# A router's expert blocks and dense units on one core: units in four of five beats, accumulations half a beat sooner

### What does this kernel compute?

```python
x = x + attention(layernorm(x))           # q, k = elu(.) + 1; causal sum of k v^T; out @ Wo.T + bo
xf = layernorm(x)
scores = softmax(xf @ gate_w.T)
topk_w, topk_i = top_k(scores, 2)         # weights divided by their sum
comb = (one_hot(topk_i, 8) * topk_w[..., None]).sum(axis=1)
h = silu(einsum('nd,edh->neh', xf, up_w) + up_b)
ye = einsum('neh,ehd->ned', h, down_w) + down_b
y = einsum('ned,ne->nd', ye, comb)
out = x + y + silu(xf @ sh_up_w + sh_up_b) @ sh_down_w + sh_down_b
```

### What was edited?

The units of the last tile stand in four of every five beats, where they stood in each, so that they end in slot 44 (was 42). ADD of block k comes at the end of beat k + 2, behind UP of block k + 2 and TX of block k + 3, where it came in the first half of beat k + 3; the list ends one beat sooner for it.

```diff
 def beats_of_slot(s):
-    last = NB + 2
+    last = NB + 1
@@ first_half(k)
     if k + 1 < NB:
         out.append(("META", k + 1))
-    if 0 <= k - 3 < NB:
-        out.append(("ADD", k - 3))
     if 0 <= k - 2 < NB:
         out.append(("DN", k - 2))
@@ second_half(k)
     if k + 1 < NB:
         out.append(("TX", k + 1))
+    if 0 <= k - 2 < NB:
+        out.append(("ADD", k - 2))
     return out
@@
 def units(n, half):
-    step = 2 * (n - FIRST_UNIT_SLOT) + half // 2
+    beat = 2 * (n - FIRST_UNIT_SLOT) + half // 2
+    if beat % 5 == 4:
+        return []
+    step = beat - beat // 5
     if half % 2 == 0:
         return [("DZ", step)] if 0 <= step < UNITS else []
     return [("DY", step - 1)] if 0 <= step - 1 < UNITS else []
```

### Where does the old version spend its time?

The page is one execution under the profiler, slowest core; times in us unless marked ns, Lnnn a source line. Parts: engine busy times, 40 slices in busy tenths (PEclk is TensorE's granted clock), DMA queues, the critical chain, the costliest instruction groups (busy, mean ns, idle before and its releaser), DMA issues.

```text
span 633.8 us, 15363 instructions
## 1 busy us (share of the span) xinstructions
PE 537.2 (85%) x5108; PEld 482.8 (76%) x5108; DVE 429.4 (68%) x1386; ACT 326.2 (51%) x754; POOL 331.2 (52%) x375
## 2 busy tenths in 40 slices
PE   2778888689689998999899989998987788999960
PEld 2667767578578887888789878987876688999950
DVE  4476668566966877687778967896688546555530
ACT  3666664546446455645565546555533454555530
POOL 2053352841565367746765577556756754445431
PEclk9999899799989989998999999999999889999995
DMA  5112212210131324332332233322323333333222
GB/s 185 34 44 84 67 36 67 101 36 18 60 101 27 69 60 94 52 69 54 78 71 64 48 85 70 63 56 70 68 35 101 61 59 51 51 69 52 43 43 25
DMA packets 27196, 39.96 MB, mean 63 GB/s; under 512 B 3968, under 2 KB 20352, under 8 KB 27104
## 3 DMA queue, kind: packets, MB, share of 16 engines
q0 software_dynamic: 14784, 24.11, 19.4%
q1 hardware_dynamic: 12304, 14.72, 7.4%
q10 hardware_dynamic: 32, 0.13, 0.1%
HBM read 19.05 MB, written 20.04 MB: 62 GB/s over the span
## 4 chain that ended last, share of the span: by engine, by line
PE 28%; DVE 7%; issue 5%; DMA 5%; POOL 3%; ACT 2%; POOLq 0%; DVEq 0%; ACTq 0%
PE ps L567 6%; PE ps L569 6%; PE ps L568 6%; DMA out<-late,tok_of 4%; POOL out L552 1%; DVE work L1038 1%; PE ps L640 1%; PE ps L588 1%; PE ps L776 1%; POOL h_lo L518 1%; PE ps L766 1%; PE ps L757 1%; POOL late L540 1%; PE ps L778 1%; DMA late<-xs_rows,block_row 1%
## 5 line engine op out<-in xcount | busy, mean ns | idle before, releaser
L552 POOL DMA_INDIRECT out<-late,tok_of x63 | 100.3, 1593 | 77.5 <-DVE w_of L1275 35.3
L1038 DVE TENSOR_TENSOR work<-ps,cst 128x512 f32<-128x512 f32 x128 | 81.6, 679 | 0.0
L540 POOL DMA_INDIRECT late<-xs_rows,block_row x63 | 63.8, 1013 | 29.0 <-issue 23.6
L486 POOL TENSOR_TENSOR rstd<-var,minus_half 128x2 f32<-128x2 f32 x16 | 12.1, 758 | 105.4 <-DVE var L1017 105.4
L528 POOL DMA_INDIRECT xs_rows<-rows,row_at x56 | 55.6, 992 | 15.9 <-issue 14.2
L953 ACT ACTIVATE late<-ps,w_of 128x256 f32<-128x256 f32 x63 | 29.7, 471 | 55.0 <-PE ps L569 52.3
L864 ACT ACTIVATE o_slot<-ps 128x512 f32<-128x512 f32 x32 | 19.1, 598 | 49.6 <-PE ps L640 49.6
L504 POOL TENSOR_TENSOR rstd<-var,minus_half 128x1 f32<-128x1 f32 x32 | 22.2, 692 | 40.1 <-DVE var L1071 40.0
L1292 DVE TENSOR_TENSOR hbT_lo<-ps,hbT_hi 128x256 fp32r<-128x256 f32 x63 | 26.7, 424 | 19.5 <-ACT hbT_hi L946 18.3
L567 PE MATMUL ps<-dn_hi,hbT_hi 128*128 x126 | 36.4, 289 | 2.2 <-DVE hbT_lo L1292 2.1
L1284 DVE SCALAR_TENSOR_TENSOR late<-late,ps 128x256 f32<-128x256 f32 x63 | 26.1, 415 | 17.6 <-ACT late L941 17.4
(11 more groups left out here) (246 smaller groups left out, 2045.3 us busy)
## 6 DMA issues: line engine op xcount, KB each, us to landing
x_in<-in_x SPq DMA_DIRECT2D x16, 256.0 KB, 2.8
out<-x SPq DMA_DIRECT2D x16, 256.0 KB, 2.3
late<-in_w_up SPq DMA_DIRECT2D x9, 256.0 KB, 2.8
late<-in_w_down SPq DMA_DIRECT2D x9, 256.0 KB, 3.3
late<-in_w_att SPq DMA_DIRECT2D x4, 256.0 KB, 4.9
late<-xs_rows,block_row POOLq DMA_INDIRECT x63, 2.8
out<-late,tok_of POOLq DMA_INDIRECT x63
xs_rows<-rows,row_at POOLq DMA_INDIRECT x56
```

Of the source, the lines that this page charges most:

```text
L540: pool.indirect_dma_start(xs[k % XS_RING].bitcast(I32), None, xs_rows, bass.IndirectOffsetOnAxis(block_row[:, k:k + 1], 0)).then_inc(gathe ...
L552: pool.indirect_dma_start(out, bass.IndirectOffsetOnAxis(tok_of[:, k:k + 1].bitcast(U32), 0), y[k % Y_RING], None, compute_op=ALU.add).the ...
L1038: dve.tensor_tensor(work[:, k % 4, :, :], bank(a)[:, :].rearrange("p (j n) -> p j n", j=4), causal.unsqueeze(1).to_broadcast([P, 4, P]), A ...
```

### How fast was the old version?

| | before |
|---|---|
| time, median of 3 | 638.38 us |
| profiled execution | 635.6 us |
| its span | 633.8 us |
| TensorE (PE) busy | 537.2 us, 85% |
| VectorE (DVE) busy | 429.4 us, 68% |
| ScalarE (ACT) busy | 326.2 us, 51% |
| GpSimd (POOL) busy | 331.2 us, 52% |
| accumulating DMAs (L552) | 63, GpSimd busy 1593 ns at each |

### What was expected?

The prediction took the kernel's end to be bound by GpSimd's accumulations, each waiting for the one before to land, 4.71 us apart. A shorter queue gave 638.4 - 5.2 = 633.2 us, range 630.5 to 635.8.

### What happened to the run time?

The kernel now needs 2.3% more time.

| | before | changed |
|---|---|---|
| time, median of 4 | 638.12 us (634.82 to 639.36) | 651.55 us (649.05 to 657.88) |
| ratio to before | | 1.0234, 95% interval 1.0151 to 1.0316 |
| profiled execution | 635.6 us | 650.86 us |
| its span | 633.8 us | 649.0 us |
| mean granted TensorE clock | 0.964 | 0.943 |

The changed kernel is slower by 2.3% (by the ratio; the medians are 13.4 us apart). It has the same number of instructions (15363), and yet, in the two profiled executions, TensorE is busy for 10.5 us more and idle for 4.7 us more. So the fall from 0.964 to 0.943 is somewhat larger than the usual one; the changed kernel's four executions had 0.932 to 0.943.

A forecast was written before the change was run, and what follows sets the result against it.

The forecast's parts named there:

- The earlier place of the accumulation matters little.: At the kernel's end, GpSimd runs ahead and starts an accumulation 0.79 us after its result is emptied; no gain counted.
- The strongest way to the other side: 0.25 us lost in each of some 41 beats, 643 us: Attention stages: GpSimd stands at accumulations whose product is being made, delaying later pieces; 10 us lost; slower: chance 0.05.
- It also moves gathers behind accumulations, but they are fetched three beats ahead.: GpSimd's order: gathers come behind accumulations, but are fetched three beats ahead; no loss counted.
- The change removes no work; TensorE's total stays, so it should end near 614.: TensorE's end: same work in total, so its last matmul should again end near 614 us.
- The queue at the end, 5.7 us less, 5.2 after a deduction.: Kernel's end: unit-free beats spread out, so last accumulation starts 5.2 us after TensorE's end, against 10.9; 0.5 deducted.

### Why was the prediction wrong?

**The main cause.** The change made the kernel slower because its accumulations (the indirect DMAs by which GpSimd adds a block's rows to the output), half a beat sooner, came to stand ahead of GpSimd's short pieces in the attention slots, above all ahead of the power and the shift of the second layer norm. With the accumulations alone put back and the dense units left in four of five beats, the kernel took 630.4 us, faster than before (ratio 0.9886, 0.9842 to 0.9930). With the accumulations sooner and the units in every beat it took 656.6 us (1.0306, 1.0252 to 1.0361). The two parts together measured 651.6 us against 638.1. So the prediction of 633.2 us had summed the good part and left the bad one out of its sum. Beside the new places of the units, the earlier accumulations cost 651.6 - 630.4 = 21.2 us.

**How the delay reaches the clock.** In a slot that scatters a tile's rows GpSimd delivers the layer norm's factors 2.0 us late; ScalarE, in order, waits for them with a finished product behind it; TensorE waits for that product's PSUM bank (7.5 us in all, 0.9 before). At the tile looked at closely, the one scattered in slot 23, TensorE's wait of 2.47 us was followed by 4 us at a mean granted clock of 0.66 where the kernel before had 1.00, so 2 us of delay became 3.4 us of loss. The Trainium skill, "TensorE: Matmul & The Clock Gate", section "What's actually happening", says that the array is throttled by default and that activity releases it; the trace agrees (after the wait 0.66 here; with the power put later in the kernel before 0.50, and 0.97 in the next 4 us, with TensorE busy throughout). Over the whole kernel the clock was 0.964 in the profiled execution before and 0.943 in that of the changed kernel. Most of the growth of the span is TensorE's busy time (10.5 us) and less is its idle time (4.7 us), which fits the lower clock, as the work is the same.

**Step by step.**

- *"The earlier place of the accumulation matters little."* This step failed: the sum put it at nothing, and it cost 21.2 us. It was judged at the end of the kernel, where GpSimd has nothing else to do, and there it holds: with the accumulations sooner and the units in every beat the last accumulation started 9.4 us after its eviction, and 9.3 us before. In the attention slots each accumulation takes 1.6 us of GpSimd. In a slot that scatters a tile, the number of accumulations that GpSimd works through between its wait for the variance and the power rose from one to two. In the slot behind, the accumulation right ahead of the power also waits for the one before to land (1.8 us of idle GpSimd in the case looked at).
- *"The strongest way to the other side: 0.25 us lost in each of some 41 beats, 643 us", at a chance of 0.05.* This way said that GpSimd stands at an accumulation whose product is just being made, and that scatters, state masks and the power come later. It named the pieces that suffer rightly, and was priced too low in size (10 us, where 21.2 were lost) and in chance. In the slots looked at it had the wait wrong: GpSimd lost its time to the accumulation's own 1.6 us, and to the landing of the one before, and only in the last scatter slot to a long wait for the product (6.1 us idle). Nor is the loss spread over the beats; it stands at the few slots that scatter a tile and those behind them. Moving the power and the shift ahead of the slot's second accumulation took the changed kernel from 651.6 to 639.7 us; moving the slot's first accumulation ahead of the piece for which GpSimd idles anyway took it to 644.5; both gave 634.9. In reverse, the kernel before with the power behind two scatters (about 2.6 us of GpSimd) took 654.8 us. The row that warned of it was on the page of before: ScalarE idle for 25.4 us, ten times, for GpSimd's shift. Where ScalarE already waits for the shift, a later shift delays it at once.
- *"It also moves gathers behind accumulations, but they are fetched three beats ahead."* Right within a tile, wrong at its start: the first gathers of a tile (the reads of its first blocks' rows) need its scatters and table and come just in time. TensorE waited 1.1 us for rows in the changed kernel; with the power moved ahead of the second accumulation 7.8 us, with both moves 5.9 us, and the kernel stayed 4.5 us above the one with the accumulations where they were. That these waits make up those 4.5 us is likely, not shown.
- *"The change removes no work; TensorE's total stays, so it should end near 614."* The work stayed, its time did not: TensorE ended at 631.4 us, 17.3 us later than before. With the units' change alone it ended at 613.7 us, as forecast.
- *The queue at the end, 5.7 us less, 5.2 after a deduction.* With the units' change alone the last accumulation started at 619.65 us instead of 624.99, 5.3 us sooner: this term was right, in the profiled executions. The medians of that kernel and of the one before are 7.8 us apart, more than the term gives, and where the other 2.5 us lie is open. In the changed kernel it started 640.32 - 631.39 = 8.9 us after TensorE's end, against 5.9 us with the units' change alone. Most of these 3 us are there from block 52 on: its accumulation followed the one before by 6.7 us instead of some 4.7, and so started 5.6 us after the end of its eviction, against 2.7 us with the units' change alone. Why that step was long is not shown. A store of 256 KB of the units' results was issued 0.9 us after the accumulation ahead of it, and landed after 4.4 us (the median of these stores is 2.2); but in the kernel with the units' change alone a store issued 1.6 us after an accumulation also took 4.4 us, and the next accumulation followed after 4.5 us. The margin is thin: four beats of 5.2 us and one of 2.4 make 23.2 us for five accumulations, which take 5 x 4.7 = 23.5.

**The last tile, and what stays open.** With the accumulations sooner and the units in every beat, chunk 31 is 10.0 us behind the kernel before, but the blocks from number 43 on are 16.9 us behind. So 7 of the 17 us are lost around the last scatter, between chunk 31 and block 43. The traces show the same wait at work there: ScalarE waits for the factors of chunk 31 for 3.9 us in the kernel before and for 6.5 us in the changed kernel, and between the evictions of blocks 38 and 39 the changed kernel loses 4.6 us more. GpSimd's and ScalarE's timelines of the changed kernel:

```profile
518.70 1.57 POOL L555 DMA_INDIRECT out<-late,tok_of  x1 [1.86 <-DVE w_of L1278]
519.76 1.13 POOL L507 TENSOR_TENSOR rstd<-var,minus_half 128x1 f32<-128x1 f32 x1
...
521.29 0.60 ACT L878 ACTIVATE rows<-x,shift,rstd 128x256 f32<-128x256 f32 x1 [6.55 <-POOL shift L510]
```

With the power moved ahead of the second accumulation ScalarE's wait is 3.6 us and the loss between the two blocks 1.2 us; with both moves 3.8 and 1.3 us; with only the first accumulation moved 7.1 and 4.6 us. What the rest of the loss there is made of, no run took by itself.

### What carries over to other kernels?

An engine that is half idle (GpSimd was busy 52% here) can still have stretches with no slack. Before moving a piece in such an engine's list, look at what stands behind it up to its next pause, and who waits for that: an engine that works in order hands a delay to everything behind, and a row like "ScalarE idle 25.4 us for GpSimd's shift" marks the spot. A piece that no one needs soon belongs ahead of a wait that is there anyway, and behind the short pieces that feed the critical engines; and a move that is meant for the end of a kernel is better made only there (no run here tried that).

### What did the runs show of the hardware?

- A small operation of GpSimd right behind an accumulating DMA is recorded at about twice its length: the power took 1.18 us behind one and 0.59 us behind a scatter, the state mask 1.22 and 0.65 us. The two records overlap (the DMA's of 372.58 + 1.60 us ends after the power's start at 373.61). From the start of the accumulation to the end of the power it is 2.21 us, which is 1.60 and 0.59 one behind the other; so it is likely that the accumulation holds the engine for its 1.6 us and the power takes its usual time.
- An accumulating DMA holds GpSimd for 1.6 us, a gather or scatter of about the same rows for 1.0 us. The Trainium skill, "DMA: Bandwidth & Descriptors", section "SWDGE vs HWDGE vs iDMA", says that accumulation in a DMA is to be had from GpSimd only and that a core of GpSimd computes the descriptors by program; that the issue takes engine time agrees with the trace, in these sizes.
- Accumulations that each wait for the landing of the one before follow each other mostly every 4.4 to 4.9 us at the end of the kernel, now and then after 5.1 to 5.7 and once after 6.7 us.
- TensorE's clock reacts to small differences: a wait of 0.53 us at the start of slot 24 left it at 1.00, one of 2.47 us in the same place was followed by 4 us at 0.66, and behind waits of 3.0 to 3.1 us there were 4 us at 0.50, which is 1.2 GHz.
